# Last expert layer of a four-layer tower: rows turned two steps ahead, expert numbers read in twos, rows of two pairs in one transfer

### What is the reference?

```python
def swiglu5(h, alpha, gate_scale, up_shift, gate_clamp_raw, up_clamp_raw):
    gate_clamp = jax.nn.softplus(gate_clamp_raw)
    up_clamp = jax.nn.softplus(up_clamp_raw)
    g = jnp.clip(h[..., ::2], -gate_clamp, gate_clamp)
    u = jnp.clip(h[..., 1::2], -up_clamp, up_clamp)
    return g * jax.nn.sigmoid(g * alpha) * gate_scale * (u + up_shift)
...
h = xf @ shared_w1 + shared_b1
t = swiglu5(h, *shared_act)
z = t @ shared_w2 + shared_b2
w, idx = jax.lax.top_k(jax.nn.softmax(xf @ gate_w + gate_b, -1), K)
w = w / jnp.sum(w, axis=-1, keepdims=True)
cw = jnp.sum(jax.nn.one_hot(idx, E) * w[..., None], axis=1)
he = jnp.einsum('nd,edh->enh', xf, expert_w1) + expert_b1[:, None, :]
te = swiglu5(he, ...)           # scalars of each expert
oe = jnp.einsum('enh,ehd->end', te, expert_w2) + expert_b2[:, None, :]
y = jnp.einsum('ne,end->nd', cw, oe)
return (y + z).reshape(shape)
```

### What was edited?

Rows are turned and copied one step earlier (two steps ahead of the product that uses them instead of one). VectorE forms, once, a code of two expert numbers for each pair (first x 16 + second), and SyncE reads one code per pair and splits it. The rows of two pairs come in one transfer of 256 KB, into a ring of eight pairs instead of four.

```diff
+    XRING = 8
...
+        code = sb("code", [1, B * NB // 2], I32)
+        x, xT = sb("x", [P, XRING, 2, D]), sb("xT", [P, 2, 2 * P])
...
-                for n in blocks(j):
-                    s, e = n % STAGES, sp.value_load(r.owner[0:1, n // NB, n % NB:n % NB + 1], min_val=0, max_val=E - 1)
+                both = sp.value_load(code[0:1, j - SHARED:j - SHARED + 1], min_val=0, max_val=E * E - 1)
+                for n, e in zip(blocks(j), (both // E, both % E)):
+                    s = n % STAGES
                     if n >= STAGES:
                         sp.wait_ge(down_ready, SHARED + (n - STAGES) // 2 + 1)
                     sp.dma_start(packed[:, s, :], m.packed_dram[bass.ds(e, 1), :, :].rearrange("e p f -> p (e f)")).then_inc(staged[s], 16)
...
-                if q >= 4:
-                    sp.wait_ge(x_turned, q - 3)
-                sp.dma_start(x[:, q % 4, :, :], r.rows_dram[b][n * P:(n + 2) * P, :].rearrange("(k p) d -> p k d", k=2)).then_inc(x_in[q % 4], 16)
+                if q >= XRING:
+                    sp.wait_ge(x_turned, q - XRING + 2)
+                sp.dma_start(x[:, at:at + 2, :, :].rearrange("p q k d -> p (q k) d"),
+                             r.rows_dram[b][n * P:(n + 4) * P, :].rearrange("(k p) d -> p k d", k=4)).then_inc(x_in[at // 2], 16)
 
             sp.wait_ge(m.s_packed, 48)
+            sp.wait_ge(coded, 1)
             for j in range(SHARED, SHARED + 3):
                 load(j)
-            for j in range(SHARED, SHARED + 3):
-                rows(j)
+            rows(SHARED)
+            rows(SHARED + 2)
             for j in range(SHARED, PAIRS):
+                if j % 2 == 0 and j + 4 < PAIRS:
+                    rows(j + 4)
                 if j + 3 < PAIRS:
-                    rows(j + 3)
                     load(j + 3)
...
         # TensorE, turn
-                pe.wait_ge(x_in[q % 4], 16 * (q // 4 + 1))
+                pe.wait_ge(x_in[q % XRING // 2], 16 * (q // XRING + 1))
...
         # TensorE, end of iteration j
-                if SHARED <= j + 4 < PAIRS:
-                    turn(j + 4)
+                if j + 4 == SHARED:
+                    turn(SHARED)
+                if SHARED < j + 5 < PAIRS:
+                    turn(j + 5)
...
         # ScalarE, iteration j
-                if SHARED <= j + 3 < PAIRS:
-                    flip(j + 3)
+                if SHARED <= j + 4 < PAIRS:
+                    flip(j + 4)
...
         # VectorE, before the loop
+            by_pair = r.owner[0:1, :, :].rearrange("g b (n k) -> g (b n) k", k=2)
+            dve.scalar_tensor_tensor(code[:, :], by_pair[:, :, 0], float(E), by_pair[:, :, 1], ALU.mult, ALU.add).then_inc(coded, 1)
```

More of the change, by code:

```diff
@@ L1499, in l3_experts @@
         gT = sb("gT", [G, N])
-        x, xT = sb("x", [P, 4, 2, D]), sb("xT", [P, 2, 2 * P])
+        code = sb("code", [1, B * NB // 2], I32)
+        x, xT = sb("x", [P, XRING, 2, D]), sb("xT", [P, 2, 2 * P])
         gate, up_, sig, te = (sb(k, [L3_I, LAG, 2, P]) for k in ("gate", "up", "sig", "te"))
@@ L1509, in l3_experts @@
         staged = [sem(f"staged{k}") for k in range(STAGES)]
-        x_in = [sem(f"x_in{k}") for k in range(4)]
+        x_in = [sem(f"x_in{k}") for k in range(XRING // 2)]
         scattered, y_out = [sem(f"scattered{b}") for b in range(B)], [sem(f"y_out{k}") for k in range(4)]
@@ L1518, in l3_experts @@
         stored, lifted = sem("stored"), sem("lifted")
-        gates_turned, gates_in, bias_ready, bias_added, h_step = (
-            sem(k) for k in ("gates_turned", "gates_in", "bias_ready", "bias_added", "h_step"))
+        gates_turned, gates_in, bias_ready, bias_added, h_step, coded = (
+            sem(k) for k in ("gates_turned", "gates_in", "bias_ready", "bias_added", "h_step", "coded"))
         block = ctx.enter_context(nc.Block())
@@ L1545, in rows @@
                 q = j - SHARED
-                b, n = q // (NB // 2), 2 * (q % (NB // 2))
+                b, n, at = q // (NB // 2), 2 * (q % (NB // 2)), q % XRING
                 if n == 0:
                     sp.wait_ge(scattered[b], 16 * 2 * CH)
-                if q >= 4:
-                    sp.wait_ge(x_turned, q - 3)
-                sp.dma_start(x[:, q % 4, :, :], r.rows_dram[b][n * P:(n + 2) * P, :].rearrange("(k p) d -> p k d", k=2)).then_inc(x_in[q % 4], 16)
+                if q >= XRING:
+                    sp.wait_ge(x_turned, q - XRING + 2)
+                sp.dma_start(x[:, at:at + 2, :, :].rearrange("p q k d -> p (q k) d"),
+                             r.rows_dram[b][n * P:(n + 4) * P, :].rearrange("(k p) d -> p k d", k=4)).then_inc(x_in[at // 2], 16)
             sp.wait_ge(m.s_packed, 48)
+            sp.wait_ge(coded, 1)
             for j in range(SHARED, SHARED + 3):
                 load(j)
-            for j in range(SHARED, SHARED + 3):
-                rows(j)
+            rows(SHARED)
+            rows(SHARED + 2)
             for j in range(SHARED, PAIRS):
+                if j % 2 == 0 and j + 4 < PAIRS:
+                    rows(j + 4)
                 if j + 3 < PAIRS:
-                    rows(j + 3)
                     load(j + 3)
@@ L1601, in turn @@
                 for k in range(2):
-                    ins = pe.transpose(ps_x[:, q % 2, k * P:(k + 1) * P], x[:, q % 4, k, :], m.ident)
+                    ins = pe.transpose(ps_x[:, q % 2, k * P:(k + 1) * P], x[:, q % XRING, k, :], m.ident)
                 ins.then_inc(x_turned, 1)
```

### Where does the old version spend its time?

How to read it: one execution, slowest core, us unless ns; L and a number is a source line. 1 busy time by engine, 2 the same in 40 slices (tenths; PEclk the granted TensorE clock), 3 DMA queues, 4 the chain that set the end, 5 groups by cost and what they waited for, 6 DMA issues and landing times. The chain is left out here.

```text
span 1485.7 us, 29930 instructions
## 1 busy us (share of the span) xinstructions
PE 1156.4 (78%) x10544; PEld 803.5 (54%) x10544; DVE 1154.7 (78%) x2164; ACT 655.5 (44%) x1184; POOL 657.5 (44%) x569
## 2 busy tenths in 40 slices
PE   5878999998589987888777777777777775758661
PEld 3735666665479976645444444444444444547551
DVE  4676766562625589589999999999999995767884
ACT  4253434332125422156555555555555552014661
POOL 2033325230276762235555555555555554207144
PEclk9889999999689989899999999999999997969995
DMA  4090000000248610000000000000000000004782
GB/s 135 1 266 2 2 2 3 2 2 2 63 136 230 200 36 1 1 1 1 1 0 0 0 0 0 0 0 0 0 0 0 0 1 0 3 5 131 217 232 75
DMA packets 83644, 65.02 MB, mean 44 GB/s; under 512 B 14203, under 2 KB 74005, under 8 KB 83285
## 3 DMA queue, kind: packets, MB, share of 16 engines
q1 hardware_dynamic: 63124, 46.86, 11.5%
q10 hardware_dynamic: 16320, 8.40, 1.9%
q0 software_dynamic: 4096, 8.40, 1.8%
HBM read 43.70 MB, written 22.28 MB: 44 GB/s over the span
## 5 line engine op out<-in xcount | busy, mean ns | idle before, releaser
L1202 POOL TENSOR_TENSOR ta_ex<-ta_ex,ta_left 128x1024 f32<-128x1024 f32 x128 | 301.6, 2356 | 261.3 <-DVE ta_left L1251 261.3
L1021 PE MATMUL ta_ps_s<-ta_kT,ta_qz 128*128 (+1 forms) x512 | 255.2, 623 | 0.3 <-ACT ta_ex L1129 0.3
L1071 PE MATMUL ta_ps_t<-consts,ta_ex 128*128 128x128 f32 x1024 | 144.4, 286 | 140.6 <-POOL ta_ex L1202 138.2
L1071 PEld LDWEIGHTS ta_ps_t<-consts,ta_ex 128*128 128x128 f32 x1024 | 113.7, 144 | 229.5 <-POOL ta_ex L1202 206.2
L1235 DVE MAX8 ta_top<-ta_ps_s 128x8 f32<-128x1024 f32 x128 | 154.7, 1209 | 4.2 <-PE ta_ps_s L1021 4.2
L1241 DVE MATCH_REPLACE8 ta_left<-ta_etop,ta_ex 128x1024 f32<-128x1024 f32 x128 | 153.5, 1200 | 0.0
L1246 DVE MAX8 ta_second<-ta_left 128x8 f32<-128x1024 f32 x128 | 153.5, 1199 | 0.0
L1251 DVE MATCH_REPLACE8 ta_left<-ta_second,ta_left 128x1024 f32<-128x1024 f32 x128 | 153.5, 1199 | 0.0
L1129 ACT ACTIVATE ta_ex<-ta_ps_s,ta_ntop 128x1024 f32<-128x1024 f32 x128 | 140.3, 1096 | 0.0
L1021 PEld LDWEIGHTS ta_ps_s<-ta_kT,ta_qz 128*128 128x128 f32 x512 | 89.7, 193 | 74.6 <-issue 71.2
L2962 ACT ACTIVATE l1h_score<-l1h_work 128x2048 f32<-128x2048 f32 (+1 forms) x40 | 68.5, 1712 | 106.4 <-PE l1h_work L2769 106.4
(11 more groups left out here) (639 smaller groups left out, 2546.4 us busy)
## 6 DMA issues: line engine op xcount, KB each, us to landing
l1f_arena<-in_L_ffn_W_dram SPq DMA_DIRECT2D x46, 256.0 KB, 3.7
l3e_packed<-l3f_packed SPq DMA_DIRECT2D x64, 160.0 KB, 2.9
l3f_rows<-l1f_zero SPq DMA_DIRECT2D x2, 2048.0 KB, 13.3
l3e_x<-l3f_rows SPq DMA_DIRECT2D x32, 128.0 KB
l3e_outs<-l3e_y ACTq DMA_DIRECT2D x32, 128.0 KB, 3.1
l1f_rows<-l1f_zero SPq DMA_DIRECT2D x2, 1472.0 KB, 9.4
l1f_arena<-l1f_rows SPq DMA_DIRECT2D x46, 64.0 KB, 3.6
l1e_outs<-l1e_y ACTq DMA_DIRECT2D x46, 64.0 KB, 3.0
```

Of the source, the lines that this page charges most:

```text
L1021: ins = pe.matmul(ps_s[:, i % 2, half * BANK:(half + 1) * BANK], qz[:, odd, h, :], kT[:, grp, bass.ds(at.key0[i // PAIR] + half * BANK, BA ...
L1071: ins = pe.transpose(ps_t[:, j * P:(j + 1) * P], ex[:, i % 4, j * P:(j + 1) * P], m.ident)
L1202: pool.tensor_tensor(ex[:, i % 4, :], ex[:, i % 4, :], left[:, i % 4, :], ALU.subtract).then_inc(kept, 1)
```

### How fast was the old version?

| what | value |
|---|---|
| median of 3 runs (lowest, highest) | 1485.04 us (1481.46, 1486.34) |
| profiled execution: its time, its span | 1487.46 us, 1485.7 us |
| busy over the whole span: PE, DVE, ACT, POOL | 78%, 78%, 44%, 44% |
| the stage's first work on TensorE | 1337.95 us |
| first transfer of sorted rows issued | 1360.51 us |
| last up-product begins | 1449.04 us |
| gathers of the second sequence begin | 1460.49 us |
| DMA in that stage: weights, rows, results | x64 of 160 KB, x32 of 128 KB, x32 of 128 KB |

### What happened to the run time?

The edit saved 0.66% of the run time.

| | before | after |
|---|---|---|
| median (lowest, highest) of 7 runs each, taken side by side | 1483.6 us (1477.87, 1486.34) | 1470.47 us (1467.99, 1476.69) |
| ratio of the times, 95% interval | | 0.9934 (0.9915 to 0.9954) |
| profiled execution: its time, its span | 1487.46 us, 1485.7 us | 1468.95 us, 1467.1 us |
| last layer's expert stage, first product to the end of the span | 147.75 us (from 1337.95) | 137.41 us (from 1329.69) |

The account below looks back on a forecast made before the run. The expert-pair loop was bound at 2.70 us by the chain through ScalarE's rows copy, with SyncE as slow. At most 0.40 a step, taken as 0.33 over some 30, saves 10: 1485.0 less 10 gives 1475 us, range 1470.5 to 1480.5.

Parts of the forecast that it names:

- The ring through the copy of the rows: Expert-pair loop: up-product, ScalarE's bias copy and sigmoid, its copy of the next turned rows, next up-product; repeats every 2.70 us.
- VectorE's 2.30: Expert-pair loop: VectorE's work on one pair, 1401.78 to 1404.08, idle 0.40 us; the next limit after the rows' copy.
- SyncE would have held the loop at its old pace: Expert-pair loop: SyncE's weight transfers, number reads and rows' transfer fill the 2.70 us, so the earlier turn alone would not do.
- The price of a number read, 0.54 us: SyncE's queue: estimated as the 1.44 us of two weight transfers with a read between, less two issues of 0.45.
- Both of SyncE's savings: SyncE, per pair: one number read removed (0.54 us) and half of the rows' issues (0.22), leaving about 2.0 us.
- The DMA engines at 0.95: Expert-pair loop: busy share 0.81 at 2.70 us becomes 0.95 at 2.30 with the same bytes; tight, keeping some gain.
- The way to the other side: Expert-pair loop: transfers stay at their limit, step 2.70, first transfer delays the first pair some 2 us; 1487 us, slower 0.03.
- 0.33 us over some 30 steps: Expert-pair loop: saving taken per step, from at most 0.40 (12 us), reduced for engine waits and full DMA engines; 10 us.

### Why was the prediction right?

The prediction was 1475 us, 10 us less than before, in a range from 1470.5 to 1480.5. Measured were 1470.47 us, 0.03 below that range's low edge, and a ratio of 0.9934, which is 9.8 us. The saving is the one that was forecast. The time itself lies 4.5 us under the 1475 for other reasons: the kernel before was itself lower in the later runs, 1483.6 us instead of 1485.0, and executions differ by some us in stages that did not change (8.3 us between the two profiled ones). So what bears the prediction out is the step and the stage, which lost 10.3 us, and not the time in microseconds.

The main cause: the up-product of each pair of expert blocks no longer waits for ScalarE to copy that pair's rows, and SyncE, which was just as slow as that ring, was relieved at the same time. The loop's step went from 2.70 to 2.32 us, which is VectorE's own work. Neither half does it alone. With the earlier turn alone the kernel took 0.9981 of the time before (0.9963 to 1.0); with SyncE's lighter work alone it took 1.0027 (1.0008 to 1.0045); together 0.9934.

Point by point:

- **The ring through the copy of the rows set the 2.70 us.** Right. With only SyncE's work changed, the step stayed at 2.68 and TensorE waited for that copy 29 times, 25.4 us in all. With the whole change the chain of waits of the loop is VectorE's.
- **VectorE's 2.30 comes next.** Right. The step measured 2.32: from start to start 0.72, 0.43, 0.45 and 0.62 us of VectorE's four kinds of instruction, and 0.10 of gap before the next step.
- **SyncE would have held the loop at its old pace.** Right, and this is what the trace before only hinted at, since an engine that issues transfers counts as idle. With the earlier turn alone SyncE ran through at 2.69 us per pair. Its start ahead of the products lasted for some eight steps of 2.33, then TensorE waited 13 times for rows to turn, 10.8 us, and of 10.3 us in the stage only 1.1 were left.
- **The price of a number read, 0.54 us.** Right: two weight transfers take 0.89 us without one between them and 1.44 with it, 0.55. SyncE was put at 2.0 us per pair and needed 1.92.
- **Both of SyncE's savings were counted together, to bring it to 2.0.** Over 32 pairs either is enough in the trace. The earlier turn with one number read per pair, but rows pair by pair in the ring of four, took 0.9922 of the time before (0.9896 to 0.9948) with steps of 2.33: SyncE's 2.21 us per pair is less than VectorE's step, so it does not live on a lead. The earlier turn with the rows of two pairs, but two number reads, left SyncE at 2.46 us, above VectorE's step; its lead lasted nearly to the end, and the stage was 9.7 us shorter in the trace, though the time was only 0.9964 of that before (0.9944 to 0.9984). On top of the single number read, the rows of two pairs added nothing that the runs can show.
- **The DMA engines at 0.95 would keep some of the gain.** The level was right (0.92 busy, 255 GB/s); the cost was not there. Weights landed 3.5 us after their issue instead of 2.9, and no product of the full change waited for them in the loop.
- **The way to the other side: the transfers carry no more, the loop stays at 2.70, and a first transfer twice as large holds up the first pair by some 2 us, for 1487 us.** It did not come: the step fell to 2.32. TensorE did wait 1.14 us for it, but not for its size as far as the runs show: with the earlier turn and a first transfer of 128 KB it waited 1.55 and 1.87 us. In all six kernels the first turn of sorted rows begins 25.2 to 25.9 us after the stage's first product; SyncE cannot issue that transfer before GpSimd's scattered rows have landed, for which its queue waited 16.2 us in the kernel after.
- **0.33 us over some 30 steps.** Two sizes off, and by luck they cancel. The step gave 0.37, but over 25 steps: in most of the first six VectorE also adds the shared expert's results (0.60 us), and those steps went only from 2.77 to 2.61 on average. 25 x 0.37 and 6 x 0.15 make some 10.2; from the first up-product of sorted rows to the last it was 83.91 us before and 73.65 after, 10.26 less, and the stage lost 10.3.

On SyncE the Trainium skill, "Perfetto Trace Analysis", section "What 'DMA-bound' means", says that a kernel can be bound by the sequencer that issues transfers, that its track is then solid with transfer instructions, and that large descriptors are the remedy. The first part agrees with the trace of the earlier turn alone. The second does not: of 2.69 us per pair the three transfer instructions take 1.13 (0.45 and twice 0.34), and the rest goes mostly to reading numbers. On the third no run here bears: the change halves the number of row transfers, but the DMA engines move the same 65.0 MB in almost as many packets (83386, before 83644). What relieved SyncE was fewer instructions, a number read or half of the row issues.

### What carries over to other kernels?

Before a wait is taken out of a ring, count the time per step of every engine that turns with it, and above all of the one that issues the transfers: add up its starts and not its busy time, because it can be full while the page counts it as idle. If two rings have the same period, removing one shows nothing, or shows a gain only while the other's head start lasts, so test them apart and together. Look for the smallest part that relieves the second ring for good; here one number read less per pair brought SyncE under VectorE's step (2.21 us and 2.33), and the larger transfers were not needed beside it. A saving that leaves the second ring slightly slower (2.46 us) can still look complete in a loop that ends before the lead is used up.

### What did the runs show of the hardware that was not expected?

- A number that SyncE reads from memory into a register costs 0.57 us before the next instruction: 0.27 for the load, 0.15 for register operations, 0.02 for the range check, the rest gaps. That is more than issuing a transfer of 160 KB (0.34) or 256 KB (0.43). The Trainium skill, "DMA: Bandwidth & Descriptors", section "Latency and other measured facts", gives about 600 ns as the floor of a tensor load; the load instruction itself took 272 ns in the median of the 64 in the kernel before, so that the figure fits the whole sequence and not the load.
- The issue of one row transfer hardly depends on its size: 0.44 us for 128 KB, 0.43 for 256 KB. So half as many issues are worth half of 0.44 per pair and no more.
- After the two longest waits for the first rows, TensorE's granted clock came down to 0.50, the 1.2 GHz level. With only SyncE's work changed it waited 1.73 us, until 1354.4 us, and the clock was 0.50 from 1356.4 to 1363.2 us; with only the earlier turn it waited 1.87 us, until 1354.4 us, and the clock was 0.50 from 1355.9 to 1359.2 us. In the other three kernels with a wait there (1.14 us with the whole change, 1.32 with the earlier turn and the rows of two pairs, 1.55 with the earlier turn and one number read per pair) it stayed at 1.00 over the 14 us around. Each is a single execution, and that the wait brought the clock down was not tested. With only SyncE's work changed the two steps in that stretch took 2.0 us longer than before.
